# A state-space layer with a top-2 expert layer on eight cores: z groups and down units spread evenly over the scan, z through DRAM, output weight casts moved to the projection

**Profiler page.** The page is one execution under the profiler, slowest core; times in us unless marked ns, Lnnn a source line. Parts: engine busy times, 40 slices in busy tenths (PEclk is TensorE's granted clock), DMA queues, the critical chain, the costliest instruction groups (busy, mean ns, idle before and its releaser), DMA issues. The chain is left out here.

```text
span 2593.9 us, 42924 instructions; the slowest of 8 cores (2544.5 to 2593.9 us)
## 1 busy us (share of the span) xinstructions
PE 2371.0 (91%) x13636; PEld 1125.6 (43%) x13636; DVE 1347.4 (52%) x2090; ACT 1083.5 (42%) x1440; POOL 432.3 (17%) x466
## 2 busy tenths in 40 slices
PE   4998899989999999957589999999979979999999
PEld 2664444544544444423234444444434434444444
DVE  4766633433333333338596776777757734433332
ACT  3863344433433434336475665665646620000000
POOL 0000122222232222202231121221111000000000
PEclk9999999999999999978899999999989989999999
DMA  9632627376366366355856668868573555644331
GB/s 219 206 123 48 135 77 145 82 146 145 86 129 134 82 146 135 82 105 129 165 152 137 150 133 160 162 139 171 115 159 85 131 186 200 219 155 170 130 130 49
DMA packets 187599, 353.48 MB, mean 136 GB/s; under 512 B 66328, under 2 KB 132120, under 8 KB 169336
## 3 DMA queue, kind: packets, MB, share of 16 engines
q0 software_dynamic: 67600, 156.38, 33.0%
q1 hardware_dynamic: 107574, 178.65, 20.7%
q10 hardware_dynamic: 12210, 15.70, 1.9%
HBM read 893.12 MB, written 109.08 MB: 386 GB/s over the span
## 5 line engine op out<-in xcount | busy, mean ns | idle before, releaser
L915 PE MATMUL psumAll<-xnTb,wx 128*128 128x512 bf16 x2176 | 490.8, 381 | 2.1 <-PEq L492 2.1
L1587 PE MATMUL psumAll<-wbuf,early 128*128 128x512 bf16 x1248 | 306.9, 390 | 23.8 <-ACT yst L1664 20.7
L915 PEld LDWEIGHTS psumAll<-xnTb,wx 128*128 128x128 bf16 x2176 | 211.9, 98 | 251.3 <-issue 10.5
L897 PE MATMUL psumAll<-wbuf,upbuf 128*128 128x512 bf16 x1248 | 295.5, 391 | 19.6 <-DMA wbuf<-wup,wi 19.6
L1495 POOL DMA_INDIRECT wbuf<-wdn,wi x152 | 156.5, 1029 | 729.3 <-PE psumAll L1587 720.5
L1061 DVE SCALAR_TENSOR_TENSOR cacc<-psumAll,convw_s,cacc 128x1023 f32<-128x1023 f32 (+2 forms) x204 | 260.7, 1278 | 11.5 <-DVE cacc L1061 0.5
L1998 PE MATMUL psumAll<-wo,late 128*128 128x512 bf16 x1056 | 233.0, 382 | 0.0
L756 POOL DMA_INDIRECT wbuf<-wup,wi x156 | 154.8, 992 | 445.9 <-PE psumAll L897 419.4
L1587 PEld LDWEIGHTS psumAll<-wbuf,early 128*128 128x128 bf16 x1248 | 122.1, 100 | 175.3 <-issue 44.8
L897 PEld LDWEIGHTS psumAll<-wbuf,upbuf 128*128 128x128 bf16 x1248 | 117.8, 100 | 176.1 <-issue 54.8
L1958 DVE SCALAR_TENSOR_TENSOR acc<-psumAll,rst,acc 128x512 f32<-128x512 f32 x64 | 47.8, 749 | 279.7 <-PE psumAll L1998 279.3
(11 more groups left out here) (231 smaller groups left out, 3200.5 us busy)
## 6 DMA issues: line engine op xcount, KB each, us to landing
ys<-yst SPq DMA_DIRECT2D x156, 128.0 KB, 3.1
wx<-wx POOLq DMA_DIRECT2D x34, 512.0 KB, 5.6
xt<-x SPq DMA_DIRECT2D x16, 1024.0 KB, 7.3
early<-xg SPq DMA_DIRECT2D x32, 512.0 KB, 5.0
ygt<-ygs SPq DMA_DIRECT2D x128, 128.0 KB
acc<-x SPq DMA_DIRECT2D x16, 1024.0 KB, 6.3
out<-acc SPq DMA_DIRECT2D x16, 1024.0 KB, 4.7
xg<-xgst SPq DMA_DIRECT2D x63, 256.0 KB, 2.3
```

The costliest lines, as they stand in the source:

```text
L897: m = e.matmul(bank[:, :], xT[b % 2][:, k * 128:(k + 1) * 128], wbuf[h][:, k * 512:(k + 1) * 512], start=False, stop=(k == KT - 1))
L915: m = e.matmul(pb[conv_bank(n, b2)][:, :], wx[j % 3][:, k * 128:(k + 1) * 128], self.xnT[:, k, t0:t0 + 512], start=(k == 0), stop=(k == KT ...
L1587: m = e.matmul(bank[:, :], hd[b % 2][:, j * 128:(j + 1) * 128], w[:, j * 512:(j + 1) * 512], start=(j == 0), stop=(j == 7))
```

**Starting point.**

| what | us |
|---|---|
| measured, 3 runs | 2571.04, 2596.65, 2597.78 (median 2596.65) |
| the profiled execution's own time | 2595.46 |
| its span, core 5, the slowest | 2593.9 |
| span of the shortest core (core 1) | 2544.5 |
| PE busy in that span | 2371.0 (91%) |
| DVE busy | 1347.4 (52%) |
| ACT busy | 1083.5 (42%) |
| mean granted TensorE clock, core 5 | 0.960 |

**Computes.**

```python
xn = _layernorm(x)
# branch 1: state-space layer, 64 heads of 64, state 128, inner width 4096
zxbcdt = xn @ in_proj_w.T                       # 2048 -> 8512
z, xBC, dt = split(zxbcdt, [4096, 4096 + 4352])
xBC = silu(causal_conv4(xBC) + conv_b);  x, B, C = split(xBC, ...)
y = Y_diag + Y_off + x * D                      # chunked scan over the tokens, per head
y = norm_w * (y * rsqrt(mean(y*y))) * silu(z)
branch1 = y @ out_proj_w.T                      # 4096 -> 2048
# branch 2: 8 experts, the two best for each token
h = silu(xn @ Wup[e].T + bup[e])                # 2048 -> 1024
branch2 = sum_e score[e] * (h @ Wdown[e].T + bdown[e])
out = x_in + branch1 + branch2
```

**Modification.** The 96 z groups are made in items 6 to 121 at an even pace, ahead of the items that use them; each is gated into a buffer of its own, stored in DRAM and loaded again two items before its use. The 156 down units are spread evenly over items 2 to 119. The weight loads for z move with their groups. The 24 casts of output weights are issued in phase 2 instead of items 40 to 111. The gathers of the first down weights are issued at the start of phase 3 instead of the end of phase 2. The 16 masked B-C products are made four at a time. Rows `ygs` have four buffers instead of three. Two small constants move to a scope that ends with phase 2, to make room. The waits for the stores of x on ACT and DVE stand at other places.

```diff
     def load_z(self, e, k):
+        src = (self.zs_h[c * CH:(c + 1) * CH, fs * 512:(fs + 1) * 512] if fs < 2
+               else self.zg_h[k - 2 * NCH])
+        e.dma_start(self.z16[k % 3], src).then_inc(self.s_zl[k % 3], 16)
...
 # phase 2, pool
+                if 12 <= n < 60 and n % 2 == 0:
+                    o, q = divmod((n - 12) // 2, 8)
+                    cols = slice(q * 2048, (q + 1) * 2048)
+                    e.dma_start(self.wob_h[o, :, cols], self.wo_h[1 + o, :, cols]
+                                ).then_inc(self.s_wob[o], 16)
...
-            for q in range(4):
-                e.wait_ge(s_um, 2 * NBLK - 1 + q // 2)
-                e.indirect_dma_start(self.w_piece(q), None, self.wdn_h[q],
...
 # phase 3
-        D0, D1, DQ = 4, 121, 45
+        D0, D1 = 2, 120
+        Z0, Z1 = 6, 122
         def downs(k):
...
+            w = D1 - D0
+            return range(NDU * (k - D0) // w, NDU * (k - D0 + 1) // w)
+        def zgroups(k):
+            if not Z0 <= k < Z1:
+                return range(0)
+            w = Z1 - Z0
+            return range(NZ * (k - Z0) // w, NZ * (k - Z0 + 1) // w)
...
 # phase 3, sync
-                if k + 2 < NZ0:
+                if k >= 1:
+                    for g in zgroups(k - 1):
+                        e.wait_ge(s_zs, g + 1)
+                        e.dma_start(self.zg_h[g], zo[g % 2][:, :]).then_inc(s_zo[g % 2], 16)
+                if k + 2 < NI:
                     if k >= 1:
                         e.wait_ge(s_yg, k)
+                    if k + 2 >= NZ0:
+                        g = k + 2 - NZ0
+                        e.wait_ge(s_zo[g % 2], 16 * (g // 2 + 1))
                     self.load_z(e, k + 2)
...
 # phase 3, pool
+            for q in range(4):
+                e.indirect_dma_start(self.w_piece(q), None, self.wdn_h[q],
...
             for b in range(2):
                 e.wait_ge(self.s_xst[b], 16 * 32)
             for k in range(NI):
-                if k in (6, 16):
-                    fs = 2 if k == 6 else 3
+                if k in (0, 12):
+                    fs = 2 if k == 0 else 3
                     e.dma_start(wz[fs % 2][:, :], self.wz_h[fs]).then_inc(self.s_wz[fs % 2], 16)
...
-                if k % NCH == 0 and 3 <= k // NCH <= 6:
-                    fs = k // NCH + 1
-                    e.wait_ge(s_zm, NCH * (fs - 3))
-                    e.dma_start(wz[fs % 2][:, :], self.wz_h[fs]).then_inc(self.s_wz[fs % 2], 16)
-                if 40 <= k < 112 and k % 3 == 0:
-                    n = (k - 40) // 3
-                    o, q = divmod(n, 8)
...
+                for fs in range(4, 8):
+                    if k == zitem[NCH * (fs - 3) - 1] + 1:
+                        e.wait_ge(s_zm, NCH * (fs - 3))
+                        e.dma_start(wz[fs % 2][:, :], self.wz_h[fs]
+                                    ).then_inc(self.s_wz[fs % 2], 16)
 # phase 3, tensor
                 ydiag(k)
-                if NZ0 <= k + 1 < NI:
-                    zgroup(k + 1)
+                for g in zgroups(k):
+                    zgroup(g)
 # phase 3, vector
-            def gate_z(k):
-                n = k - NZ0
-                e.wait_ge(s_zt, n + 1)
-                e.wait_ge(s_yg, k - 2)
-                e.scalar_tensor_tensor(z16[k % 3], zt[n % 2], 1.0, pb[0][:, :],
+            def gate_z(g):
+                e.wait_ge(s_zt, g + 1)
+                if g >= 2:
+                    e.wait_ge(s_zo[g % 2], 16 * (g // 2))
+                e.scalar_tensor_tensor(zo[g % 2][:, :], zt[g % 2], 1.0, pb[0][:, :],
                                        ALU.add, ALU.mult).then_inc(s_zs, 1)
```

More of the change, by code:

```diff
@@ L103, in build @@
         self.zs_h = self.dint("zs", [T, 1024], BF16)
+        self.zg_h = self.dint("zg", [6 * NCH, 128, 512], BF16)
         self.xg_h = self.dint("xg", [32, 2, 128, 8 * 128], BF16)
@@ L113, in build @@
         self.ygt_h = self.dint("ygt", [NCH, 128, I4], BF16)
-        self.idf = self.sb("idf_s", [128, 128], F32)
         self.id16 = self.sb("id16", [128, 128], BF16)
@@ L124, in build @@
         self.eqT = self.sb("eqT", [16, NBLK], BF16)
-        self.bup = self.sb("bup16", [16, HE], BF16)
         self.wi = self.sb("wi", [128, NBLK], I32)
@@ L146, in build @@
         self.wz = [self.early[:, b * KT * 512:(b + 1) * KT * 512] for b in range(2)]
+        self.idf = self.sb("idf_s", [128, 128], F32, p12)
+        self.bup = self.sb("bup16", [16, HE], BF16, p12)
         self.smallS = self.sb("smallS", [128, NTT * 80], F32, p12)
@@ L230, in load_z @@
         fs, c = divmod(k, NCH)
-        e.dma_start(self.z16[k % 3],
-                    self.zs_h[c * CH:(c + 1) * CH, fs * 512:(fs + 1) * 512]
-                    ).then_inc(self.s_zl[k % 3], 16)
+        src = (self.zs_h[c * CH:(c + 1) * CH, fs * 512:(fs + 1) * 512] if fs < 2
+               else self.zg_h[k - 2 * NCH])
+        e.dma_start(self.z16[k % 3], src).then_inc(self.s_zl[k % 3], 16)
     def gather_rows(self, e, last, t, ya, yb):
@@ L286, in phase1 @@
         s_hst = [self.sem(f"hi_stored{b}") for b in range(2)]
-        s_zst = [self.sem(f"za_stored{b}") for b in range(4)]
+        s_zst = self.s_rows = [self.sem(f"gated_rows_stored{b}") for b in range(4)]
         def sync(e):
@@ L798, in pool @@
                         up_weights(2 * h + 1, b + 1)
-            for q in range(4):
-                e.wait_ge(s_um, 2 * NBLK - 1 + q // 2)
-                e.indirect_dma_start(self.w_piece(q), None, self.wdn_h[q],
-                                     bass.IndirectOffsetOnAxis(self.wi[:, 0:1], 0),
-                                     bounds_check=row, oob_is_err=False
-                                     ).then_inc(self.s_wd[q], 16)
         def tensor(e):
@@ L1322, in phase3 @@
         wz = [self.late, self.sb("wzs1", [128, KT * 512], BF16, st)]
-        dfx = [self.sb(f"dfx{b}", [128, 512], BF16, st) for b in range(2)]
+        yst = [self.sb(f"yst{b}", [128, 512], BF16, st) for b in range(6)]
+        ygs = [self.sb(f"ygs{b}", [128, 512], BF16, st) for b in range(4)]
+        dfx = self.sb("dfx", [128, 512], BF16, st)
         P32 = self.sb("P32", [128, 512], F32, st)
@@ L1327, in phase3 @@
         XD = [self.sb(f"XD{b}", [128, 512], BF16, st) for b in range(2)]
-        yst = [self.sb(f"yst{b}", [128, 512], BF16, st) for b in range(4)]
-        ygs = [self.sb(f"ygs{b}", [128, 512], BF16, st) for b in range(3)]
         Mt = [self.sb(f"Mt{b}", [128, 1024], BF16, st) for b in range(3)]
@@ L1332, in phase3 @@
         yg = [self.sb(f"yg{b}", [128, 512], BF16, st) for b in range(2)]
+        zo = [self.sb(f"zo{b}", [128, 512], BF16, st) for b in range(2)]
         s_g = self.sem("g_matmul")
@@ L1342, in phase3 @@
         s_zs = self.sem("z_gated")
+        s_zo = [self.sem(f"z_group_stored{b}") for b in range(2)]
         s_yo = self.sem("yoff_matmul")
@@ L1358, in phase3 @@
         s_ye = self.sem("ygT_evicted")
-        s_ygst = [self.sem(f"ygT_stored{b}") for b in range(3)]
+        s_ygst, YG0 = self.s_rows, 16 * 8
         s_dn = self.sem("down_matmul")
         s_de = self.sem("down_evicted")
-        s_ys = [self.sem(f"rows_stored{b}") for b in range(4)]
+        s_ys = [self.sem(f"rows_stored{b}") for b in range(6)]
         NI = 8 * NCH
         NDU = 4 * NBLK
-        NZ0 = 2 * NCH
-        D0, D1, DQ = 4, 121, 45
+        NZ0, NZ = 2 * NCH, 6 * NCH
+        D0, D1 = 2, 120
+        Z0, Z1 = 6, 122
         def downs(k):
-            if k < D0 or k >= D1:
+            if not D0 <= k < D1:
                 return range(0)
[L1372 to L1377, removed]
+            w = D1 - D0
[5 more added lines that the diff above has]
+            return range(NZ * (k - Z0) // w, NZ * (k - Z0 + 1) // w)
+        zitem = {g: k for k in range(NI) for g in zgroups(k)}
         def first_downs(k):
@@ L1432, in store_y @@
                 e.wait_ge(s_ye, k + 1)
-                e.dma_start(self.ygt_h[c, :, fs * 512:(fs + 1) * 512], ygs[k % 3][:, :]
-                            ).then_inc(s_ygst[k % 3], 16)
+                e.dma_start(self.ygt_h[c, :, fs * 512:(fs + 1) * 512], ygs[k % 4][:, :]
+                            ).then_inc(s_ygst[k % 4], 16)
             def store_rows(n):
@@ L1470, in sync @@
                     e.wait_ge(s_zm, 5 * NCH)
-                    for b in range(3):
-                        e.wait_ge(s_ygst[b], 16 * len(range(b, 7 * NCH + 2, 3)))
+                    for b in range(4):
+                        e.wait_ge(s_ygst[b], YG0 + 16 * len(range(b, 7 * NCH + 2, 4)))
                     e.dma_start(self.ygc0, self.ygt_h[0]).then_inc(self.s_ygc[0], 16)
@@ L1476, in sync @@
             store_y(NI - 1)
-            for b in range(3):
-                e.wait_ge(s_ygst[b], 16 * len(range(b, NI, 3)))
             for b in range(4):
-                e.wait_ge(s_ys[b], 16 * (NDU // 4))
+                e.wait_ge(s_ygst[b], YG0 + 16 * len(range(b, NI, 4)))
+            for b in range(4):
+                e.wait_ge(s_ys[b], 16 * len(range(b, NDU, 4)))
```

(88 more changed lines are left out.)

**Predicted.** VectorE was taken to bound scan items without z groups, TensorE those with them, full DMA stretches breaking both. Gains of 47 us (22, 15, 5, 5) less costs of 8 and 5 gave 2597 - 34 = 2563 us, range 2525 to 2603.

**Effect.** Run time went up by 1.1%.

The changed kernel is slower: the ratio of its time to that of before is 1.0106, with a 95% interval from 1.0077 to 1.0135 (20 runs each; medians 2622.64 and 2587.86 us). Some executions of either kernel show one die at a lower clock; the ratio leaves them out, which is why it is nearer to 1 than the medians are.

The account below looks back on a forecast made before the run.

Parts of the forecast that it names:

- z's way through DRAM: In the scan: storing and reloading z was called small beside the 132 GB/s in flight and given no cost.
- The even spread: Early scan items without z groups: TensorE's spare 13% of about 170 us makes 22 us of z work free.
- The handover: From projection into scan: moving the first down weights' gathers takes 15 us off the 15.0 us block-change wait.
- a clock that recovers sooner: Around the handover into the scan: the granted clock recovers sooner, a gain of 5 us.
- 8 us paid back: Scan items 0 to 8: gathers and first z weights bring part of the 1140 us stall back, costing 8 us.
- The casts: Output-weight casts leaving the scan thin its DMA bursts, perhaps 5 us gained; in phase 2 they may add 5 us.
- The other side: In the scan: full DMA stretches grow, z buffers hold VectorE and TensorE, six 10 us bursts, 2625 us; slower 0.11.

**Why the prediction was wrong.**

The prediction was 2563 us, 34 us faster; the kernel became 1.06% slower (interval 0.77 to 1.35%), about 27 us. The step that failed is the one that set z's way through DRAM at nothing, because it is "small beside the 132 GB/s in flight"; the runs put it at 2.35% of the time, about 61 us.

**The main cause: sending the scan's z through DRAM.** With the change complete but the z stores and loads left out, the time was 0.987 of before's (0.979 to 0.996); with them it is 1.011. So the round trip costs 2.35% of the time, about 61 us of 2588; with both intervals that is some 37 to 85 us. In the profiled executions the scan grew by it from 909.8 to 944.4 us in the mean over the cores. By bytes the trip is small: 25.2 MB on 353 MB, in 27,652 packets more, of about 912 bytes in the mean. The mean rate hides that the scan's DMA engines are full in some stretches and half idle in others: of 95 stretches of 10 us, 27 on each core had a DMA share of 0.95 or more. At 1310 to 1320 us of the changed kernel the share was 1.02, and there the engines' work hung on 128 KB transfers of one queue, issued 16 to 22 us before they landed: VectorE stood 4.01 us for a z load (one that the kernel before makes too), ScalarE 4.75 us for the store of down rows.

Where the cost lies shows in TensorE's idle time (us, mean over the eight cores of one profiled execution each):

| kernel | 1150 to 1350 us | 1350 to 2000 us |
|---|---|---|
| before | 46.2 | 21.8 |
| before, with the casts of output weights moved | 47.7 | 7.9 |
| changed | 17.6 | 43.1 |
| changed, z stores and loads left out | 24.6 | 22.6 |
| changed, z transfers kept but VectorE not waiting for them | 21.9 | 42.0 |

The even spread fills TensorE in the early items as forecast, and the round trip takes that back in the late ones.

**How it costs.** In two ways, told apart by a kernel that keeps the z transfers but does not let VectorE wait for them: it stood at 1.001 of before (0.997 to 1.005). VectorE's waits for a free z output buffer and for the z load (26.8 and 20.4 us in the changed kernel, mean over the cores, 1200 to 2000 us) are thus worth about 1.0 point, and what stays about 1.4; by the scan's means it is 6.0 and 28.6 us, so the split is rough. What stays is felt by what shares the queue: ScalarE's wait for row stores was 59.1 us against 23.3 us without the trip. It is two things that no run here parts. One is the traffic. The other is the order in SyncE's program, which stands for the gated z before it issues the row stores of the same item: they went out 4.4 us after the end of their eviction in this kernel and 4.2 us in the changed one, against 0.6 us without the trip (means over the cores).

The Trainium skill, page "DMA: Bandwidth & Descriptors", section "Issuing engines are not separate DMA queues", says that transfers issued by the scalar, sync and gpsimd engines run on the same 16 DMA engines and interleave, so that another issuing engine saves only issue time. The run with the z transfers issued from ScalarE agrees in so far as nothing was gained: 1.021 of before. It did save the late issue of the row stores (0.3 us after their eviction, and ScalarE waited 7.0 us for them instead of 40.2 us). But TensorE then waited 64 us on the slowest core for the 6 KB decay rows of ScalarE's queue, and ScalarE itself stood for z.

**The even spread** was forecast at 22 us for the free share of TensorE in the early items. The runs agree with that as far as they can tell: from the kernel before with only the casts moved (0.998) to the changed one without the round trip (0.987) are 1.1%, some 27 us, with intervals nearly as wide; by the stage means, scan and gap shrank by 18.9 us. Moving the gathers, which is within it, gave nothing. The fourth buffer for the rows `ygs` is within it too, and was not run alone: VectorE's wait for the stores of y fell from 23.5 to 0.7 us. In one early stretch TensorE was full at 10.00 of 10 us where before, in a stretch in which VectorE was busy for 9.52 of 10 us, it was at 8.67.

**The handover** was forecast at 15 us gained for the gap, 5 us for a clock that recovers sooner, and 8 us paid back. The gap of TensorE fell from 12.9 to 2.3 us, so 10.6 us gained, and about all of it was paid back inside the scan: with the gathers of the first down weights put back at the end of the projection the kernel was at 1.010 against 1.011, and gap and scan together at 949.1 against 946.7 us. The clock gave nothing that shows: over the scan's first 100 us the granted clock was 0.83 in both kernels (mean over the cores).

**The casts** were forecast at 5 us gained in the scan and 5 us lost in the projection. The balance of nearly nothing was right, the two terms were far too small: moved alone, they shortened the scan with its gap from 953.2 to 931.0 us, ended the projection 8 us later, and left the time at 0.998 (0.993 to 1.002). In the changed kernel they would have cost 42 us in the scan, and put back there they ended the projection at 1123.6 us, against 1136.6 to 1145.5 us in the executions with them outside. That the balance came out is luck: neither term was near. The prediction used the same average view of the DMA engines here as it did for z.

**The other side** was named, z buffers holding the engines at every burst, with 2625 us; slower as a whole was given a chance of 0.11. The way was nearly right. What it missed is that the buffers are not the whole: with four of them VectorE waited 66.7 us for the z load on the slowest core, and none of its main waits was for the z store.

What stays open: how much of the trip's cost is traffic and how much the order in SyncE's program, and whether fewer and larger z transfers, or a z kept on chip for part of the scan, would save the gain. None of this was tried. Nor was the row ring: the changed kernel has six buffers for the down rows, but its evictions and stores go round four of them, as before. The 8 to 22 us of the projection were not traced to one wait.

**What to carry to other kernels.**

Where the DMA engines alternate between full and half idle, price an added transfer by the full stretches: see which small transfers stand in its queue there and how many items of slack each consumer has, since the mean rate says nothing. Look at the issuing program too: a transfer that must wait for its data holds back all that the same program issues after it. Breaking a direct hand-over between engines by a trip through DRAM adds both traffic and waits, and here cost more than the better balance of engines gave. When a balance argument has several parts, ask for each what it does to the transfers, and test the one that adds traffic first.

**What was not expected of the hardware.**

- A 128 KB store that lands in 4.4 us in the median took up to 31.0 us in the changed kernel, and before, with a median of 3.1 us, up to 38.2 us (the row stores of the slowest core, as far as the trace tells their landing). The median says little about a buffer ring's depth.
- In a full stretch, 1295 to 1325 us of core 7, the hardware queue of all the small transfers of SyncE had 29.7% of the 16 engines' time and the software queue, which then carried the down weights, 70.1%:

```profile
q0 software_dynamic: 815, 3.79, 70.1%
q1 hardware_dynamic: 3221, 2.88, 29.7%
```

- Twenty-four casts of 512 KB cost the scan 22 us in the kernel before and 42 us in the changed one, while the mean DMA share from 1200 to 2000 us stood at 0.57 on core 0 of the kernel before with the casts moved and 0.67 without. Costs of transfers did not add up linearly.
